# A graph layer's edge counts: built transposed for 43 destinations at a time, with the neighbour product taken first

### Which function is being tuned?

```python
agg = segment_sum(x[src], dst, num_segments=1250)
cnt = segment_sum(ones(40000), dst, num_segments=1250)
agg = agg / maximum(cnt, 1.0)[:, None]
h = x @ w_self.T + agg @ w_neigh.T + bias
x1 = layernorm(x + relu(layernorm(h) * gamma + beta))
out = layernorm(x1 + transformer(x1, src, dst, ...))   # its attention runs over the same edges
```

### Which lines change?

The counts are built transposed, sources on the partitions. With source s written as 128 a + b, the first one-hot is b (128 columns) and the second is the key 10 d + a for the 43 destinations d of a window (430 columns), so that a single product of 128 by 430 adds a chunk to the counts of all 1250 sources and 43 destinations. Each tile of destinations has three windows (43, 43 and 42), each with its own PSUM bank. Loops go over pairs of chunks, and eight slots hold one-hots in rotation, addressed by the counter of the loop. y = x w_neigh is computed ahead (ten tiles, four of them before the first window) and split into two f16 parts; agg is then C y, and the transposes of counts and mean are gone. The degree is a product of C with a column of ones. The self product is a group of its own, with the bias in it. The splits of xT move from GpSimd to VectorE and the split of x goes; the affine part of the first norm moves from GpSimd to VectorE.

```diff
-SLOTS = 4
-NQUAD = (NCH + SLOTS - 1) // SLOTS
-NSEG = 4
+SLOTS = 2
+NPAIR = (NCH + SLOTS - 1) // SLOTS
+RING = 4
+WINDOW = [(0, 43), (43, 86), (86, 128)]
...
+WCOLS = 43 * NT
+Y_EARLY = 4
...
-        oh_src = sb("oh_src", [P, SLOTS, N], F16)
-        oh_dst = sb("oh_dst", [P, SLOTS, P], F16)
+        oh_src = sb("oh_src", [P, RING * SLOTS, P], F16)
+        oh_key = sb("oh_key", [P, RING * SLOTS, WCOLS], F16)
...
 VectorE
-            def segment(bounds, before, k):
-                with dve.Fori(bounds[k], bounds[k + 1]) as i:
+            def window(t, w, before):
+                a, b = WINDOW[w]
+                cols = (b - a) * NT
+                k = t * WINDOWS + w
+                packed = dve.value_load(ranges[0:1, 0, k:k + 1], min_val=256 * (k + 1), max_val=NPAIR * 256 * (k + 1) + NPAIR - 1)
...
+                shift = dve.snap((packed & 255) - before)
+                with dve.Fori(before, end) as j:
+                    i = dve.snap(nc.s_assert_within(j + shift, 0, NPAIR - 1, skip_runtime_bounds_check_because="pairs"))
                     for slot in range(SLOTS):
-                        dve.wait_ge(counted, (i + before) * SLOTS + (slot + 1))
-                        dve.tensor_scalar(oh_src[:, slot, :], iota[:], ids[:, 0, bass.ds(i * SLOTS + slot, 1)], None,
+                        at = bass.ds((j & (RING - 1)) * SLOTS + slot, 1)
+                        dve.wait_ge(counted, j * SLOTS + (slot + 1))
+                        dve.tensor_scalar(oh_src[:, at, :], iota[:, 0:P].unsqueeze(1), ids[:, 0, bass.ds(i * SLOTS + slot, 1)], None,
                                           ALU.is_equal)
-                        dve.tensor_scalar(oh_dst[:, slot, :], iota[:, 0:P], ids[:, 1, bass.ds(i * SLOTS + slot, 1)], None,
-                                          ALU.is_equal).then_inc(onehots, 1)
+                        dve.tensor_scalar(oh_key[:, at, 0:cols], iota[:, a * NT:b * NT].unsqueeze(1),
+                                          ids[:, 1, bass.ds(i * SLOTS + slot, 1)], None, ALU.is_equal).then_inc(onehots, 1)
...
 TensorE
+                with pe.Fori(start, end) as j:
                     for slot in range(SLOTS):
-                        pe.wait_ge(onehots, i * SLOTS + (slot + 1))
-                        for a, b in COLS:
-                            last = pe.matmul(p_cnt[:, a:b], oh_dst[:, slot, :], oh_src[:, slot, a:b], start=False, stop=False)
-                        last.then_inc(counted, 1)
+                        at = bass.ds((j & (RING - 1)) * SLOTS + slot, 1)
+                        pe.wait_ge(onehots, j * SLOTS + (slot + 1))
+                        pe.matmul(count_bank[w][:, 0:cols], oh_src[:, at, :], oh_key[:, at, 0:cols], start=False,
+                                  stop=False).then_inc(counted, 1)
...
+                if t < NT:
+                    start = window(t, 0, start)
...
+                if t:
+                    neighbours(t - 1, 0)
+                if t < NT:
+                    start = window(t, 1, start)
...
+                if t:
+                    degrees(t - 1)
+                    neighbours(t - 1, 1)
+                if t < NT:
+                    start = window(t, 2, start)
...
+                if t < NT:
+                    self_rows(t)
```

More of the change, by code:

```diff
@@ L72, in in_register @@
     return count if isinstance(count, int) else eng.compute_val(count)
[L75 to L80, removed]
 def graph_layer(nc, io, keep):
@@ L121, in graph_layer @@
-        x_lo = sb("x_lo", [P, NT, D], F16)
+        span_w = sb("span_w", [P, 2, NG, NW], F32)
+        spanT = sb("spanT", [NW, 2, NPAIR * SLOTS], F32)
+        pair_no = sb("pair_no", [NW, NPAIR * SLOTS], F32)
+        inside = sb("inside", [NW, NPAIR * SLOTS], F32)
+        lohi = sb("lohi", [NW, 8], F32)
+        ranges = sb("ranges", [1, 2, NW], I32)
+        zeros = sb("zeros", [P, 512], F16)
+        ones = sb("g_ones", [P, 2], F16)
+        ones_row = sb("ones_row", [1, P], F16)
+        oh_src = sb("oh_src", [P, RING * SLOTS, P], F16)
@@ L219, in _ @@
             pool.memset(zeros[:], 0.0).then_inc(padded, 1)
+            pool.memset(ones[:], 1.0).then_inc(padded, 1)
+            pool.memset(ones_row[:], WS).then_inc(padded, 1)
             pool.memset(xT_hi[:, :, N:NPAD], 0.0).then_inc(padded, 1)
@@ L252, in _ @@
+            for t in range(2, NT + 2):
+                if t == 2:
+                    inverse(0, stat0, rstd0, 0)
+                inverse(1, stat1, rstd1, t - 2)
+                if t <= NT:
+                    inverse(0, stat0, rstd0, t - 1)
         @block.scalar
@@ new lines, in _, with y_high, counts @@
+            act.wait_ge(ld_self, 16)
+            act.activation(w_hi[:, 0], w_raw[0], ACT.Copy, scale=WS).then_inc(self_hi, 1)
+            act.wait_ge(ld_vec, 48)
+            act.activation(b_hi[:], b_row[:], ACT.Copy).then_inc(b_hi_done, 1)
+            def y_high(t):
+                act.wait_ge(y_done, t + 1)
+                act.activation(y_hi[:, t, :], y_tile(t)[:], ACT.Copy, scale=1.0 / WS).then_inc(y_hi_done, 1)
+            def counts(t, w):
+                a, b = WINDOW[w]
+                r = min(b, rows(t)) - a
+                by_src = count_bank[w][:, 0:(b - a) * NT].rearrange("p (c s) -> p s c", s=NT)
+                act.wait_ge(cnt_done, t * WINDOWS + w + 1)
+                if t == 0 and w == 0:
+                    act.wait_ge(xT_lo_done, 1)
+                    act.wait_ge(neigh_lo, 1)
+                    act.wait_ge(self_lo, 1)
+                act.activation(edges[:, :, t * P + a:t * P + a + r], by_src[:, :, 0:r], ACT.Ln,
+                               bias=tiny[:, 0:1]).then_inc(logs_done, 1)
+                if t >= 2:
+                    act.wait_ge(agg_done, t - 1)
+                act.activation(c_hi[:, t % 2, :, a:b], by_src, ACT.Copy).then_inc(c_hi_done, 1)
@@ new lines, in edge_scores, with self_copy, output @@
+            def edge_scores(t):
+                e = edges[:, :, t * P:t * P + rows(t)]
+                act.wait_ge(no_edge_done, t + 1)
+                act.activation(e, e, ACT.Copy, scale=KAPPA).then_inc(scores_set, 1)
+            def self_copy(t):
+                if t >= 2:
+                    act.wait_ge(h_done, t - 1)
+                act.wait_ge(self_done, t + 1)
+                act.activation(hs[:, t % 2, :], self_bank, ACT.Copy, scale=1.0 / WS).then_inc(self_copied, 1)
+            def output(t):
+                act.wait_ge(rstd1, t + 1)
+                act.activation(x[:, t, :], hn[:], ACT.Identity, bias=rstd[:, 1, 2:3], scale=rstd[:, 1, 1:2]).then_inc(x1_done, 1)
@@ new lines, in _ @@
+            act.wait_ge(padded, 12)
+            for t in range(Y_EARLY):
+                y_high(t)
+            act.wait_ge(angle_ready, 1)
+            act.activation(emb, turns, ACT.Sin, scale=6.283185307179586).then_inc(emb_ready, 1)
+            for t in range(NT + 2):
+                if t < NT:
+                    counts(t, 0)
+                if t == 0:
+                    y_high(4)
+                    y_high(5)
+                    act.wait_ge(z_ready, 1)
+                    act.activation(angles[0:CE, :], noise[0:CE, :], ACT.Exp, scale=-1.0).then_inc(e_ready, 1)
+                    act.wait_ge(e_ready, 1)
+                    act.activation(angles[0:CE, :], angles[0:CE, :], ACT.Ln, bias=tiny[0:CE, 1:2]).then_inc(e_ready, 1)
+                    act.wait_ge(e_ready, 2)
+                    act.activation(angles[0:CE, :], angles[0:CE, :], ACT.Exp, scale=-1.0).then_inc(e_ready, 1)
+                if t >= 2:
+                    output(t - 2)
+                if t < NT:
+                    counts(t, 1)
+                if t == 0:
+                    y_high(6)
+                    y_high(7)
+                if t < NT:
+                    counts(t, 2)
+                if t == 0:
+                    y_high(8)
+                    y_high(9)
+                if t < NT:
+                    self_copy(t)
+                if 1 <= t <= NT:
+                    edge_scores(t - 1)
@@ new lines, in _ @@
+            for t in range(2):
+                y_low(t)
+            dve.wait_ge(self_hi, 1)
+            dve.scalar_tensor_tensor(w_lo[:, 0], w_raw[0], WS, w_hi[:, 0], ALU.mult, ALU.subtract).then_inc(self_lo, 1)
+            dve.wait_ge(b_hi_done, 1)
+            dve.tensor_tensor(b_lo[:], b_row[:], b_hi[:], ALU.subtract).then_inc(b_lo_done, 1)
+            for t in range(2, Y_EARLY):
+                y_low(t)
+            def window(t, w, before):
+                a, b = WINDOW[w]
+                cols = (b - a) * NT
+                k = t * WINDOWS + w
+                packed = dve.value_load(ranges[0:1, 0, k:k + 1], min_val=256 * (k + 1), max_val=NPAIR * 256 * (k + 1) + NPAIR - 1)
+                end = dve.snap(nc.s_assert_within(packed >> 8, k + 1, NPAIR * (k + 1), skip_runtime_bounds_check_because="pairs"))
+                shift = dve.snap((packed & 255) - before)
+                with dve.Fori(before, end) as j:
```

(216 more changed lines are left out.)

411 lines of the change are left out of this document (130 added, 281 removed).

### Where does the old version spend its time?

One profiled execution on the slowest core, in us unless ns is written; L12 is line 12 of the kernel. 1 busy time (PEld: TensorE's weight loads), 2 busy tenths in 40 slices (PEclk: granted clock), 3 DMA queues, 4 the chain that ended last, 5 costly groups with the idle time before them and its releaser, 6 DMA issues.

```text
span 1794.1 us, 29875 instructions
## 1 busy us (share of the span) xinstructions
PE 1606.6 (90%) x9608; PEld 914.6 (51%) x9609; DVE 1158.1 (65%) x2322; ACT 835.2 (47%) x1118; POOL 721.4 (40%) x614
## 2 busy tenths in 40 slices
PE   0789999998399999899999989999998999999987
PEld 0344444443246666554566655556666554665653
DVE  7788787785554665855565585645557664555665
ACT  2211111212455765644655565455657444556553
POOL 4001111112354544825444473544447434445552
PEclk9999999999599999999999999999999999999999
DMA  5000000000527866701777780057779203688631
GB/s 179 24 1 0 0 0 0 0 0 0 171 56 133 162 131 122 158 7 30 128 136 140 125 183 28 3 113 137 140 130 181 67 1 77 127 156 144 117 93 57
DMA packets 450851, 154.99 MB, mean 86 GB/s; under 512 B 423312, under 2 KB 434314, under 8 KB 450710
## 3 DMA queue, kind: packets, MB, share of 16 engines
q1 hardware_dynamic: 449746, 151.76, 42.0%
q10 hardware_dynamic: 964, 1.51, 0.3%
HBM read 43.18 MB, written 5.18 MB: 27 GB/s over the span
## 4 chain that ended last, share of the span: by engine, by line
PE 49%; DMA 6%; issue 5%; ACT 5%; DVE 4%; POOL 3%; SPq 2%; POOLq 0%; DVEq 0%; ACTq 0%
PE ps L1528 6%; DMA pT<-p 5%; PE ps L64 5%; PE ps L65 4%; PE ps L66 4%; PE psB L1508 4%; PE psA L1508 4%; PE psA L64 3%; PE psA L65 3%; PE psA L66 3%; PE psB L64 2%; PE psB L66 2%; PE psB L65 2%; PE ps L1542 2%; POOL p L1018 2%
## 5 line engine op out<-in xcount | busy, mean ns | idle before, releaser
L1018 POOL TENSOR_TENSOR p<-pr,p 128x1280 f16<-128x1280 f32 x160 | 422.5, 2643 | 444.8 <-ACT p L1144 419.5
L393 DVE TENSOR_SCALAR oh_src<-iota,ids 128x1250 f16<-128x1250 f16 x352 | 191.1, 543 | 69.4 <-PE p_cnt L573 32.6
L573 PE MATMUL p_cnt<-oh_src,oh_dst 128*128 128x512 f16 (+1 forms) x1056 | 210.0, 344 | 27.1 <-DVE oh_dst L395 27.1
L1144 ACT ACTIVATE p<-pr 128x1280 f16<-128x1280 f32 x160 | 203.2, 1270 | 15.7 <-DMA pT<-p 1.8
L1528 PE MATMUL ps<-pT,v 128*128 128x256 f16 (+3 forms) x1600 | 184.3, 270 | 13.7 <-DMA pT<-p 13.5
L1337 DVE SCALAR_TENSOR_TENSOR x<-ps,small,x 128x512 f32<-128x512 f32 (+1 forms) x160 | 119.8, 748 | 99.5 <-PE ps L66 98.5
L1528 PEld LDWEIGHTS ps<-pT,v 128*128 128x128 f16 (+1 forms) x1600 | 154.9, 98 | 49.4 <-issue 22.8
L573 PEld LDWEIGHTS p_cnt<-oh_src,oh_dst 128*128 128x128 f16 x1056 | 88.6, 98 | 145.7 <-DVE oh_dst L395 83.5
L1137 ACT ACTIVATE pr<-psB,small 128x1250 f32<-128x1250 f32 (+1 forms) x80 | 103.9, 1299 | 120.9 <-DVE small L1302 120.9
L1137 ACT ACTIVATE pr<-psA,small 128x1250 f32<-128x1250 f32 x80 | 103.3, 1291 | 104.4 <-DVE small L1302 104.4
L1302 DVE CUSTOM_DVE_ANT_0 psA<-psA,edges 128x1250 f32<-128x1250 f32 x80 | 116.8, 1460 | 45.2 <-PE psA L1508 44.8
(11 more groups left out here) (264 smaller groups left out, 3414.4 us busy)
## 6 DMA issues: line engine op xcount, KB each, us to landing
wstage<-in_m_w SPq DMA_DIRECT2D x16, 512.0 KB
pT<-p SPq DMA_TRANSPOSE x320, 3.6
wstage<-in_w_cond SPq DMA_DIRECT2D x8, 512.0 KB
pT<-in_wv SPq DMA_DIRECT2D x32, 128.0 KB, 3.2
pT<-in_wo SPq DMA_DIRECT2D x32, 128.0 KB, 2.9
wstage<-in_wq SPq DMA_DIRECT2D x6, 512.0 KB
wstage<-in_wk SPq DMA_DIRECT2D x6, 512.0 KB
x_scratch<-x SPq DMA_DIRECT2D x1, 2560.0 KB, 9.0
```

What stands on the lines that cost most here:

```text
L393: dve.tensor_scalar(oh_src[:, slot, :], iota[:], ids[:, 0, bass.ds(i * SLOTS + slot, 1)], None, ALU.is_equal)
L573: last = pe.matmul(p_cnt[:, a:b], oh_dst[:, slot, :], oh_src[:, slot, a:b], start=False, stop=False)
L1018: pool.tensor_tensor(p16[:, n % 2, 1, :], pr[:, n % 2, :], p16[:, n % 2, 0, :], ALU.subtract).then_inc(p16_lo, 1)
L1144: act.activation(p16[:, n % 2, 0, :], pr[:, n % 2, :], ACT.Copy).then_inc(p16_hi, 1)
```

### What were the times without the change?

| quantity | us |
|---|---|
| median of 3 runs | 1796.56 |
| lowest and highest run | 1795.26, 1797.0 |
| the profiled execution, its own time | 1795.91 |
| its span in the trace | 1794.1 |
| TensorE busy in the span | 1606.6 |
| VectorE busy in the span | 1158.1 |
| from 0 to 450 us: TensorE, VectorE busy | 366.99, 343.56 |

### What happened to the run time?

New time over old: 1.0126, so slower.

The kernel after takes 1818.2 us (median of four runs, 1815.65 to 1822.18) against 1795.91 us (1795.12 to 1797.0): 1.0126 times as long, 95% interval 1.0106 to 1.0145. It is slower by about 22 us, where 60 us less was forecast.

The account below looks back on a forecast made before the run. The graph layer was taken as bound by VectorE and TensorE together. Gains of 33 (pace), 25 (waits) and 3 us (tail), about 61 us, gave 1736 us, range 1690 to 1785.

Parts of the forecast that it names:

- The bare pace of the engine, 0.42 us a chunk: Graph layer's one-hots on VectorE: 128 columns in 0.17 us plus a 430-column key in 0.25, instead of 0.62 a chunk.
- The pace with its allowance, 0.50 us a chunk, a gain of 33 us: Graph layer's counting: pure pace 155 us, raised for shorter operations and address arithmetic to 185 us, against 218 before.
- TensorE far below VectorE: Graph layer's products: TensorE's 1250 columns become 430, about 0.22 us, so it no longer binds beside VectorE.
- Eight slots free most of the 32.6 us that VectorE waits for TensorE's products: Graph layer: with eight slots in rotation most of VectorE's waits go, some 25 us gained.
- About 185 pairs of chunks: Graph layer's windows: 40000 edges make 156 pairs, plus one at each of 29 inner borders, about 370 chunks.
- Thirty short loads of range values as dear as ten long ones: Start of windows in the graph layer: thirty short range loads instead of ten long ones come out even.
- A start about equal, a tail a few us shorter: Graph layer's ends: start stays about equal; tail without mean and transposes gains a few us, 3 in the sum.
- The strongest way to the other side: VectorE's loop: register arithmetic sets 1.8 us a pair, 333 us for 185 pairs, kernel near 1884 us; slower 0.11.

### Why was the prediction wrong?

The main cause of the measured outcome: after the change a pair of chunks needs 1.52 us (in some windows 1.75) because the register instructions of VectorE's loop (slot address, index of the ids, wait value, counter and branch, 838 ns a pair by their medians, and the steps between them) run one after another, longer than the four short one-hots that they feed. With VectorE's loops written out as constants alone, the kernel fell from 1818.2 to 1721.35 us and the pair to 0.81 us; with TensorE's loops written out too it fell to 1677.58 us. Writing a loop out also takes away its 30 loads of range values; on VectorE 27.3 us of idle time stood at these places in the kernel after.

- **The bare pace of the engine, 0.42 us a chunk: right.** With VectorE's loops written out, a pair took 0.81 us, 0.40 a chunk.
- **The pace with its allowance, 0.50 us a chunk, a gain of 33 us: this is the step that failed.** The prediction said that shorter operations and more address arithmetic "probably show" and set 0.08 us a chunk for it. Measured were at least 0.76 us a chunk, so 186 pairs took at least 283 us where the prediction had 185 and the kernel before 218: a loss of 65 us and more. The allowance was a guess, though rows for it existed: the view of single lines records register instructions with their times, 772 ns for four chunks in the loop before, where 2.48 us of one-hots hid them. After, 838 ns of them and the steps between them stand against 0.80 us of one-hots a pair, and they could not hide. The prediction's sentence that the profile doesn't show register arithmetic was wrong.
- **TensorE far below VectorE: missed as a limit.** Its products are short, 0.41 us a pair when written out, but its loop needs 1.2 us a pair, which the prediction did not count. It stood hidden behind VectorE's loop: once that was written out, writing out TensorE's too brought another 44 us.
- **Eight slots free most of the 32.6 us that VectorE waits for TensorE's products: the long waits did go, but the slow loop hid it.** Before, they were 11 waits of up to 3.5 us; after, the longest is 1.1 us, and with both loops written out 14.0 us of waits are left. The list of waits does book 74.7 us to TensorE's products after, but sixteen slots left 70.0 and the time at 1813.3 us, so those are no waits for slots. What the lead of eight slots is worth showed when it was taken away: with two fixed slots the pair fell to 1.17 us, long idle times ahead of one-hots (over 1.2 us each) grew from 4.3 to 79.6 us in all, and the kernel still took 1825.57 us. How much of the change after is due to the slots, and how much to a VectorE so slow that TensorE keeps up, was not separated.
- **About 185 pairs of chunks: right**, 186, with 372 one-hots of each kind against about 370 forecast.
- **Thirty short loads of range values as dear as ten long ones: about right.** The idle time ahead of the windows' first one-hots is 27.3 us after, where 30.7 us were booked to issue before. (After, 41.2 us are booked to issue, but some of that stands inside windows, between pairs.)
- **A start about equal, a tail a few us shorter: both too small.** The first one-hot came 9.6 us earlier, and the stretch from the last one-hot to the transformer's weights became 19.3 us shorter. These 29 us are why 45 us lost in the counting came out as 22, with 6 us more in the part that was left alone.
- **The strongest way to the other side was the one that happened.** It named register arithmetic as the pace and priced it at 1.8 us a pair and 1884 us in all. The pair came to 1.52 us in most windows and to 1.75 in some, and start and tail gave back what it had not counted. Slower had a chance of 0.11; no row of register instructions had been read that could weigh it.

TensorE's clock does not set the pace of the pair. Between 90 and 250 us the granted share was 1.00 before and 0.75 after, between its levels of 1.2 and 2.4 GHz; TensorE was busy for 147.24 of these 160 us before and for 116.50 after. With key and product cut to 64 columns the share in the same stretch fell further, to 0.68, the pair still took 1.52 us, and the kernel 1813.23 us, no longer than the kernel after.

The Trainium skill, in "Advanced Engine Details and Errata", section "Sequencer Loop", says that control instructions are executed by an engine's sequencer, and that engine instructions can be read and queued meanwhile. The traces agree as far as the loop before goes, whose register work left no idle time between one-hots; after, the register work is the longer, and VectorE stands empty for 0.52 us a pair.

### What carries over to other kernels?

Work out a loop's pace twice, once from the operations and once from the register instructions that the view of single lines records for the loop as it stands, and take the longer. Count the steps between the register instructions too, which here were 0.70 us of a pair's 1.52. Operations that are made shorter need fewer addresses worked out in registers per operation, not more. Keep enough operations in an iteration to cover its branch and addresses: four chunks in fixed slots ran at 1.9 us where two pairs in rotating slots took 3.04. When a wait is booked to another engine but its release lies several slots back, double the slots before you believe it.

### What did the runs show that was not expected?

The start of the layer became 9.6 us shorter, which the prediction did not count. VectorE's timeline before has two operations on ten partitions:

```profile
25.29 9.51 DVE L369 SCALAR_TENSOR_TENSOR spanT<-quad_no,spanT 10x316 f32<-10x316 f32 x1
34.83 9.87 DVE L370 TENSOR_SCALAR inside<-quad_no 10x316 f32<-10x316 f32 x1
```

GpSimd's timeline before has the splits of xT and x just then:

```profile
25.03 9.43 POOL L228 TENSOR_TENSOR xT_lo<-stage,xT_hi 128x5000 f16<-128x5000 f32 x1 [22.05 <-ACT xT_hi L269]
...
34.41 10.11 POOL L231 TENSOR_TENSOR x_lo<-x,x_hi 128x5120 f16<-128x5120 f32 x1
```

VectorE's timeline after, where GpSimd does no split:

```profile
16.29 0.47 DVE L374 SCALAR_TENSOR_TENSOR spanT<-pair_no,spanT 30x314 f32<-30x314 f32 x1
16.80 0.31 DVE L375 TENSOR_SCALAR inside<-pair_no 30x314 f32<-30x314 f32 x1
```

Each small operation of VectorE ended within 0.4 us of the long operation of GpSimd beside it, and nearly the same work takes 0.47 and 0.31 us without that. The two are 18.6 us shorter together; other work that now stands ahead of the first one-hot, such as the split of xT on VectorE (5.37 us), takes part of that back. No run here put the split back alone, so the cause is read from the two traces. The Trainium skill, in "Advanced Engine Details and Errata", section "GPSIMD Details", says that GpSimd shares a read and a write interface with VectorE and conflicts with its two-port modes and with operations that read two inputs from SBUF. The first of the two, which reads two tensors, fits that; the second reads one, and no row says in which mode it ran.

A branch back has a different recorded length by engine: VectorE's took 56 ns in the median and TensorE's 215 in the kernel after. They lie on either side of the "~108 ns" that the Trainium skill states for a compare-and-branch in "Advanced Engine Details and Errata", section "Control Flow Timing"; here the measurements decide.

In some windows the pair takes 1.75 us and in others 1.52, with the same instructions. The trace places the difference in two steps from one register instruction to the next: behind the branch, 0.26 us in the pair from 201.46 us against 0.14 in the one from 161.46, and behind the second instruction after it, 0.14 against 0.03. Why was not tried and stays open.
